# Self attention over groups of 16 positions: scores masked by a product of TensorE, or by a multiply and a sum on VectorE

## The chip, the cores and the metric

One core of a Trainium2 chip runs the whole kernel in one launch. The time is device microseconds of that core, the median of several executions. Three executions of the kernel before took 3096.48, 3085.84 and 3078.64 us; their median is 3085.84 us.

## The reference, cut to what matters

The kernel is a decoder layer with three parts, each followed by a residual and a layer norm: self attention, cross attention over a context of 1024 rows, and a mixture of experts. Only the first is touched. Its input `x` has shape (8, 512, 256); the first axis is the sequence and the second the batch, so that attention runs over 8 positions, for each of 512 columns of the batch and 16 heads:

```python
s, b, _ = inputs.shape                      # 8, 512
kv = inputs @ Wkv + bkv
k, v = jnp.split(kv, 2, axis=-1)
q = inputs @ Wq + bq                        # all to (s, b, 16, 64)
attn = jnp.einsum('sbhd,tbhd->bhst', q, k) * SCALE
attn = jax.nn.softmax(attn, axis=-1)
attn_vec = jnp.einsum('bhst,tbhd->sbhd', attn, v)
return attn_vec.reshape(s, b, H * HD) @ Wp + bp
```

## The kernel before, in words

**Tiles.** The batch is cut into 8 chunks (CH) of 4 tiles (TT), and a tile is 16 batch columns (BI) times 8 positions: 128 rows, in partition order position times 16 plus column. For one tile and one head the kernel multiplies all 128 queries with all 128 keys. Of such a 128 x 128 block only the entries with equal batch column count, which is one in each group of 16 keys: eight for a query, one for each position.

**Picking the entries (before).** A constant `mneg` holds 0 where row and column are of the same batch column and -1e30 elsewhere, in bf16. For each PSUM bank of scores (four heads, 512 columns), `scores` first multiplies `mneg` with four identities side by side (`ident4`) to write the mask into the bank (L325), and then adds the four heads' scores on top (L331). VectorE's `compact_scores` takes the maximum over each group of 16 (L502), which leaves the one entry that counts, and writes 128 x 32 numbers for the bank into `Sc`. After the four banks of a tile it takes the maximum over positions (L510) and subtracts it (L511). ScalarE takes the exponent (L421), VectorE normalises (`normalise`, L516 to L518), and GpSimd spreads the 8 probabilities back to 128 columns by multiplying with `same16`, a pattern of ones and zeros of 128 x 16 (L273). TensorE transposes the spread probabilities (L353), ScalarE copies them out (L435), and TensorE multiplies with the values (L369). ScalarE and VectorE split that result in a high and a low part (L444, L524: `lo_of_o`), TensorE projects it (L390), and VectorE adds the residual (`residual`, L534 to L541) and writes the norm (`norm`, L547).

**The banks.** PSUM has eight banks. `Slots` hands four of them in turn to the transposed input, the 24 projections of a chunk (n = 0 to 7 keys, 8 to 15 queries, 16 to 23 values, two for each tile) and the scores ("s", t, q); the other four go in turn to the transposed probabilities ("pt", t, q), the attention outputs ("o", t, k) and the projected outputs ("y", t). Each bank has a counter of fills and one of drains. TensorE waits for the drain of the bank's last user (`wait_free`). In this order

- the four banks of scores of tile 0 are those of projections 12 to 15, which ScalarE drains into `QT` (L425);
- projections 16 to 19 take the four banks of scores of tile 0, and the scores of tile 1 the banks of projections 16 to 19, which VectorE drains into `V` (L493, function `values`);
- the fourth bank of transposed probabilities of tile 1 is that of y of tile 0, and the fourth one of tile 2 is that of y of tile 1; `residual` drains it with L534.

**The order of TensorE** in a chunk (`chunk`) is written out: projections 5 to 15, scores of tile 0, projections 16 to 19, scores of tile 1, projections 20 to 23. Then, for each tile t: transposes of the probabilities, half of the scores of tile t+2, the product with the values, the other half of the scores of t+2, the projection y. For tiles 2 and 3 the next chunk's input transposes (L294) and its projections 0 to 4 stand where the scores were.

**The order of VectorE**: keys 5 to 7; for tiles 0 and 1 `compact_scores(t)`, one bank of values, `normalise(t)`, three banks of values. Then for each tile t: `residual(t - 1)`, `compact_scores(t + 2)` of two banks, `lo_of_o(t)`, `norm(t - 1)`, `compact_scores(t + 2)` of the other two, `normalise(t + 2)`. The projection y of tile t waits for `lo_of_o(t)`. A `link` is an instruction followed by a wait for its own end.

```python
for q in parts:
    key = ("s", t, q)
    wait_free(pe, key, c)
    pe.matmul(bank(key), mneg[:, :], ident4[:, :, :].rearrange("p a b -> p (a b)"),
              start=True, stop=True)
```

Of the kernel before, what the change touches and what calls it, by code (L numbers as in the profile page):

```python
# [20 lines left out]
P = 128  # L21
F32 = mybir.dt.float32
F32R = mybir.dt.float32r
BF16 = mybir.dt.bfloat16
U32 = mybir.dt.uint32
ALU = mybir.AluOpType
ACT = mybir.ActivationFunctionType
AX = mybir.AxisListType
EPS = 1e-5

S, B, D = 8, 512, 256
# [79 lines left out]
def self_attention(nc, x, Wkv, bkv, Wq, bq, Wp, bp, x1_dram, ident, identb, raw, loaded, load_next, clear):  # L111
# [1 line left out]


    CH, TT, BI = 8, 4, 16
    BIG = 1e30
    with ExitStack() as ctx:
        def sb(name, shape, dt=F32):
            return ctx.enter_context(nc.sbuf_tensor(name, shape, dt))

        def sem(name):
            return ctx.enter_context(nc.semaphore(name))
# [4 lines left out]
        wp = [sb(f"a_wp_{n}", [P, PAIRS * D], F32R) for n in "hl"]  # L127
        weights = Weights(nc, ctx, "a_w", raw, loaded, (wk, wv, wq, wp))

        mneg = sb("a_mneg", [P, P], BF16)  # L130
        ident4 = sb("a_ident4", [P, 4, P], BF16)
        same16 = sb("a_same16", [P, BI])
        bq_sb = sb("a_bq", [P, PAIRS])
        bk_sb = sb("a_bk", [P, PAIRS])
# [6 lines left out]
        KT = sb("a_KT", [P, PAIRS, TT * P])  # L141
        V = sb("a_V", [P, TT, INNER])
        Sc = sb("a_Sc", [P, 2, H, S])
# [26 lines left out]
        slots = Slots(order)  # L170
        filled = [sem(f"a_filled{i}") for i in range(8)]
        drained = [sem(f"a_drained{i}") for i in range(8)]
        consts = sem("a_consts")
# [18 lines left out]
        def wait_filled(eng, key, c):  # L192
            eng.wait_ge(filled[slots.slot(key)], slots.filled(key, c))

        def wait_free(eng, key, c):
            eng.wait_ge(drained[slots.slot(key)], slots.free(key, c))

        def bank(key):
            return ps[:, slots.slot(key), :]

        with nc.Block() as block:
# [39 lines left out]

            @block.gpsimd
            def _(pool):
                pool.memset(mneg[:, :], -BIG).then_inc(consts, 1)
                pool.memset(same16[:, :], 0.0).then_inc(consts, 1)
                pool.memset(mhalf[:, :], -0.5).then_inc(consts, 1)
                pool.wait_ge(consts, 3)
                k = 3
                for a in range(-(S - 1), S):
                    pool.affine_select(out=mneg[:, :], in_=mneg[:, :], compare_op=ALU.not_equal, fill=0.0,  # L250
                                       base=-BI * a, pattern=[[-1, P]], channel_multiplier=1).then_inc(consts, 1)
                    k += 1
                    pool.wait_ge(consts, k)
                for a in range(S):
                    pool.affine_select(out=same16[:, :], in_=same16[:, :], compare_op=ALU.not_equal, fill=1.0,
                                       base=-BI * a, pattern=[[-1, BI]], channel_multiplier=1).then_inc(consts, 1)
                    k += 1
                    pool.wait_ge(consts, k)
                for a in range(4):
                    pool.tensor_copy(ident4[:, a, :], identb[:, :]).then_inc(consts, 1)  # L260
                pool.wait_ge(consts_in, 64)
                with pool.Fori(0, CH // 2) as i:
                    for half in range(2):
                        c = 2 * i + half
                        wait_filled(pool, ("x", 1), c)
                        for t in range(TT):
                            pool.tensor_tensor(xt[:, half, t], xt[:, half, t], bp_sb[:, :], ALU.add
                                               ).then_inc(biased, 1)
                        for t in range(TT):
                            pool.wait_ge(probs, c * TT + t + 1)  # L270
                            if t:
                                wait_filled(pool, ("pt", t - 1, 3), c)
                            pool.tensor_tensor(  # L273
                                Pe[:, :, :].rearrange("p h (t b) -> p (h t) b", b=BI),
                                Sc[:, t % 2].rearrange("p h t -> p (h t)").unsqueeze(2).broadcast_to([P, H * S, BI]),
                                same16[:, :].unsqueeze(1).broadcast_to([P, H * S, BI]), ALU.mult
                            ).then_inc(spread, 1)
                            if t:
                                pool.wait_ge(var_ready, c * TT + t)
                                pool.tensor_tensor(rs[:, :], ve[:, :], mhalf[:, 0:1], ALU.pow).then_inc(rstd_ready, 1)  # L280
                        pool.wait_ge(var_ready, c * TT + TT)
                        pool.tensor_tensor(rs[:, :], ve[:, :], mhalf[:, 0:1], ALU.pow).then_inc(rstd_ready, 1)

            def fill(key, mm):
                mm.then_inc(filled[slots.slot(key)], 1)
# [34 lines left out]
            def scores(pe, c, t, parts):  # L320

                for q in parts:
                    key = ("s", t, q)
                    wait_free(pe, key, c)
                    pe.matmul(bank(key), mneg[:, :], ident4[:, :, :].rearrange("p a b -> p (a b)"),  # L325
                              start=True, stop=True)
                for q0 in parts[::2]:
                    for a in range(4):
                        for hh in range(2):
                            key, pair, own = ("s", t, q0 + hh), 2 * q0 + a, slice(hh * HD, (hh + 1) * HD)  # L330
                            mm = pe.matmul(bank(key)[:, a * P:(a + 1) * P], QT[own, pair, t * P:(t + 1) * P],  # L331
                                           KT[own, pair, t * P:(t + 1) * P], start=False, stop=True,
                                           skip_group_check=True)
                            if a == 3:
                                fill(key, mm)

# [57 lines left out]
            @block.tensor  # L394
            def _(pe):
                turn_x(pe, 0, 0, 1)
                for n in range(EARLY):
                    project(pe, 0, n)
                pe.wait_ge(consts, 3 + 15 + 8 + 4)
                with pe.Fori(0, CH // 2) as i:  # L400
                    for half in range(2):
                        chunk(pe, i, 2 * i + half, half)
# [45 lines left out]

            @block.vector
            def _(dve):  # L450
                LINKS = 5 * TT
                def x_lo(c):
                    for k in range(KD):
                        dve.wait_ge(xh, c * KD + k + 1)
# [11 lines left out]
                weights.split_lo(dve, 0)  # L466
                x_lo(0)
                dve.wait_ge(consts_in, 64)
                weights.split_lo(dve, 1)
                keys(0, 0)  # L470
                keys(0, 1)
# [6 lines left out]
                with dve.Fori(0, CH // 2) as i:  # L478
                    for half in range(2):
                        c = 2 * i + half  # L480
                        made = [0]

                        def link(ins):

                            made[0] += 1
                            ins.then_inc(dchain, 1)
                            dve.wait_ge(dchain, c * LINKS + made[0])

# [7 lines left out]

                        def compact_scores(t, parts=range(4)):

                            for q in parts:
                                key = ("s", t, q)  # L500
                                wait_filled(dve, key, c)
                                ins = dve.tensor_reduce(Sc[:, t % 2, 4 * q:4 * q + 4, :].rearrange("p h t -> p (h t)"),  # L502
                                                        bank(key).rearrange("p (a b) -> p a b", b=BI), AX.X, ALU.max)
                                if q < 3:
                                    ins.then_inc(drained[slots.slot(key)], 1)
                            if parts[-1] < 3:
                                return
                            ins.then_inc(drained[slots.slot(key)], 1)
                            dve.wait_ge(drained[slots.slot(key)], slots.drained(key, c))
                            link(dve.tensor_reduce(mx[:, :], Sc[:, t % 2], AX.X, ALU.max))  # L510
                            dve.tensor_tensor(Sc[:, t % 2], Sc[:, t % 2], mx[:, :].unsqueeze(2).broadcast_to([P, H, S]),  # L511
                                              ALU.subtract).then_inc(compact, 1)
# [63 lines left out]
                        norm(TT - 1)  # L576
                        assert made[0] == LINKS


def cross_attention(nc, x1_dram, context, cos, sin, lg, lb, cg, cb, bo, x2_dram, ident, identr, raw, loaded):  # L580
# [8 lines left out]
    with ExitStack() as ctx:  # L589
# [158 lines left out]
        with nc.Block() as block:  # L748
# [352 lines left out]
            def _(dve):  # L1101
                LINKS = 2 * CT + 2
                made = [0]

                def link(ins, b):

                    made[0] += 1
                    ins.then_inc(dchain, 1)
                    dve.wait_ge(dchain, b * LINKS + made[0])

# [60 lines left out]
                with dve.Fori(0, S) as b:  # L1171
# [118 lines left out]
                    for t in range(NT):  # L1290
                        normalise(t, x1[:, t, :], x1[:, t, :], out_ready)
                assert made[0] == LINKS + 2, (made[0], LINKS)

# [796 lines left out]
```

## Time and profile before

| | before |
|---|---|
| median of three executions, us | 3085.84 |
| span of the profiled execution, us (the page has no other time for it) | 3086.7 |
| TensorE matmul busy, us (share) | 2854.9 (92%) |
| VectorE busy, us (share) | 2202.9 (71%) |
| ScalarE busy, us (share) | 1436.9 (47%) |
| GpSimd busy, us (share) | 1584.6 (51%) |
| mean granted TensorE clock | 0.981 |

The span runs from the first to the last instruction. A share is an average over three stages with different limits; self attention is the first, and its last matmul starts at 628.28 us. Durations of matmuls overlap: in a row of several, the pitch is what one costs, and the last one's duration is what the reader of its result waits.

### The profile page before, as it was taken

To read this page: it belongs to the slowest core of one execution; us is meant where nothing else is said; L and a number is where in the kernel's file an instruction comes from. 1 tells how busy PE (TensorE), PEld (TensorE's weight loads), DVE (VectorE), ACT (ScalarE), POOL (GpSimd) and SP (SyncE) were. 2 spreads that over 40 slices of the span, in tenths; PEclk is the share of its full clock that TensorE was granted. 3 is DMA by queue.
4 is the path that set the end of the run, shared out by engine and by line. 5 is a ranking of instruction groups with operands and counts; after the bars stand their busy time and mean duration, and the time that the engine had idled before them with its cause. 6 is when DMAs were issued, how large, how long until landed. Compare 5 with 4: busy or idle time off the path is not lost. (4 is left out here: it accounts for less than half of the span.)

```text
span 3086.7 us, 52104 instructions
## 1 busy us (share of the span) xinstructions
PE 2854.9 (92%) x17208; PEld 1957.5 (63%) x17256; DVE 2202.9 (71%) x3447; ACT 1436.9 (47%) x2079; POOL 1584.6 (51%) x1053
## 2 busy tenths in 40 slices
PE   8999999969999999999999999999999969899996
PEld 6888888853554554554554455455455359899996
DVE  4555555568778778778778777877877874588876
ACT  2223222244554554654554554554554532455555
POOL 3222222227547546546546655655645616577775
PEclk9999999979999999999999999999999989999998
DMA  9000000020010010010010010010010033487776
GB/s 264 17 16 15 16 15 16 15 65 11 11 43 11 15 39 11 15 42 8 15 43 8 14 43 8 14 43 7 14 46 8 11 106 141 144 221 217 218 214 187
DMA packets 145591, 182.42 MB, mean 59 GB/s; under 512 B 17040, under 2 KB 107408, under 8 KB 145296
## 3 DMA queue, kind: packets, MB, share of 16 engines
q1 hardware_dynamic: 120992, 149.51, 15.8%
q0 software_dynamic: 14304, 18.75, 3.7%
q10 hardware_dynamic: 10000, 10.38, 1.4%
q8 instruction: 166, 2.72, 0.4%
q14 instruction: 129, 1.06, 0.1%
HBM read 115.92 MB, written 45.90 MB: 52 GB/s over the span
## 5 line engine op out<-in xcount | busy, mean ns | idle before, releaser
L826 POOL TENSOR_SCALAR raw<-raw 128x1024 f32<-128x1024 f32 x416 | 684.6, 1646 | 189.7 <-ACT raw L1081 169.2
L1081 ACT ACTIVATE raw<-b_ps 128x1024 f32<-128x1024 f32 x416 | 410.7, 1021 | 362.1 <-PE b_ps L855 314.1
L968 PE MATMUL b_ps<-raw 128*64 128x512 f32 x1664 | 423.9, 612 | 57.1 <-POOL raw L826 57.1
L1232 DVE TENSOR_TENSOR b_acc<-b_acc,raw 128x1024 f32<-128x1024 f32 x304 | 399.3, 1314 | 89.8 <-POOL raw L826 80.3
L812 POOL TENSOR_TENSOR b_knat<-raw,b_knat 128x512 fp32r<-128x512 f32 x128 | 165.2, 1291 | 398.4 <-ACT b_knat L1035 398.4
L847 PE MATMUL b_ps<-b_QH,b_KT 128*128 128x512 f32 x1024 | 322.4, 427 | 14.1 <-ACT raw L1081 8.4
L847 PEld LDWEIGHTS b_ps<-b_QH,b_KT 128*128 128x128 f32 x1024 | 167.6, 188 | 242.0 <-issue 155.7
L1692 PE MATMUL c_ps<-c_xT_l,c_w_h 128*128 128x256 f32 x1504 | 307.7, 288 | 8.0 <-DVEq L1934 4.7
L968 PEld LDWEIGHTS b_ps<-raw 128*64 128x64 f32 x1664 | 95.6, 136 | 277.3 <-POOL raw L826 160.7
L1692 PEld LDWEIGHTS c_ps<-c_xT_l,c_w_h 128*128 128x128 f32 x1504 | 245.3, 193 | 14.2 <-DVEq L1934 7.4
L1205 DVE RECIPROCAL b_r<-b_ps 128x128 f32<-128x128 f32 x256 | 239.2, 945 | 16.4 <-PE b_ps L875 14.9
L273 POOL TENSOR_TENSOR a_Pe<-a_Sc,a_same 128x2048 f32<-128x2048 f32 x32 | 117.7, 3680 | 230.3 <-DVE a_Sc L518 157.2
L1571 POOL TENSOR_TENSOR c_w_l<-c_raw,c_w_h 128x1024 fp32r<-128x1024 f32 x82 | 167.5, 2060 | 55.7 <-ACT c_w_h L1743 55.6
L855 PE MATMUL b_ps<-b_QL,b_KT 64*128 64x512 f32 x1024 | 188.0, 445 | 0.0
L502 DVE TENSOR_REDUCE a_Sc<-a_ps 128x32 f32<-128x512 f32 x128 | 80.9, 685 | 149.0 <-PE a_ps L331 149.0
L826 POOL TENSOR_SCALAR b_fifth<-b_fifth 128x1024 f32<-128x1024 f32 x96 | 137.1, 1428 | 81.3 <-ACT b_fifth L1081 76.9
L1692 PE MATMUL c_ps<-c_xT_l,c_w_l 128*128 128x256 f32 x624 | 177.4, 284 | 0.0
L1593 POOL DMA_INDIRECT c_ys<-c_yr,c_goal_u x78 | 123.6, 1585 | 82.6 <-DMA c_ys<-c_yr,c_goal_u 69.5
L1766 ACT ACTIVATE c_hT_h<-c_hid 128x512 fp32r<-128x512 f32 x110 | 69.5, 632 | 206.3 <-DVE c_hid L1932 206.2
L1135 DVE TENSOR_TENSOR raw<-b_ps,b_cos 128x512 f32<-128x512 f32 x129 | 88.9, 689 | 93.2 <-PE b_ps L891 88.4
L1055 ACT ACTIVATE b_KT<-b_ps 128x512 fp32r<-128x512 f32 x256 | 138.6, 599 | 33.1 <-PE b_ps L927 33.1
L1836 DVE TENSOR_TENSOR c_w_l<-c_raw,c_w_h 128x1024 fp32r<-128x1024 f32 (+1 forms) x82 | 129.7, 1581 | 24.3 <-ACT c_w_h L1743 24.2
(262 smaller groups left out, 7070.2 us busy)
## 6 DMA issues: line engine op xcount, KB each, us to landing
c_raw<-in_L_ffn_W_dram SPq DMA_DIRECT2D x117, 512.0 KB, 6.3
b_QH<-b_QH SPq DMA_DIRECT2D x128, 128.0 KB, 2.4
xs<-zeros ACTq DMA_DIRECT2D x1, 10140.0 KB, 55.3
c_xg<-xs SPq DMA_DIRECT2D x39, 260.0 KB, 7.5
b_rows<-in_ctx_dram SPq DMA_DIRECT2D x9, 1024.0 KB, 7.8
a_xt<-in_x_dram SPq DMA_DIRECT2D x72, 64.0 KB, 2.2
b_rows<-x SPq DMA_DIRECT2D x9, 512.0 KB, 7.0
x<-a_x1t SPq DMA_DIRECT2D x64, 64.0 KB, 1.9
```

Source lines behind the costliest of these rows:

```text
L812: pool.tensor_tensor(nat[:, :, 1:3, :], krot[:, t % 2, :].rearrange("p (q a n) -> p q a n", a=2, n=HD), nat[:, :, 0::3, :].bitcast(F32), A ...
L826: pool.tensor_scalar(pr, pr, HI, LO, ALU.min, ALU.max).then_inc(clipped, 1)
L847: pe.matmul(bank(key, hh), KT[:, 2 * p + hh, t * P:(t + 1) * P], QH[:, n % 2, hh, :], start=True, stop=False)
L855: mm = pe.matmul(bank(key, hh), KT[own, 2 * p + hh, t * P:(t + 1) * P], QL[own, n % 2, :], start=False, stop=True)
L968: mm = pe.matmul(bank(key)[hh * HD:(hh + 1) * HD, :], V[:, t, (2 * p + hh) * HD:(2 * p + hh + 1) * HD], place(unit(p, j, a))[:, hh * B:(hh ...
L1055: drain(key, act.activation(KT[:, 4 * a:4 * a + 4, t * P:(t + 1) * P], bank(key).rearrange("p (h n) -> p h n", n=P), ACT.Copy))
L1081: ins = act.activation(place(unit(p, j, a)), both(key), ACT.Exp, scale=SCALE)
L1205: ins = dve.reciprocal(r[:, a * P:(a + 1) * P], bank(key)[:, a * P:(a + 1) * P])
L1232: dve.tensor_tensor(total, total, pr, ALU.add).then_inc(acc_ready, 1)
L1571: pool.tensor_tensor(WS[m][n % 2][1][:, cols], raw[:, n % 2, m, cols], WS[m][n % 2][0][:, cols].bitcast(F32), ALU.subtract).then_inc(w_rea ...
L1692: mm = pe.matmul(ps[:, 2 * s + m, (hb % 2) * T:(hb % 2 + 1) * T], lhsT, rhs, start=(a == 0), stop=(a == 3 * KD - 1))
L1836: dve.tensor_tensor(WS[m][n % 2][1][:, cols], raw[:, n % 2, m, cols], WS[m][n % 2][0][:, cols].bitcast(F32), ALU.subtract).then_inc(w_read ...
```

## The change

No mask product: `mneg`, its 15 GpSimd selections, `ident4` and its four copies go, and so does the wait of TensorE for them. The first product of each head starts its own accumulation. `compact_scores` works on pairs of banks: it multiplies each bank by `same16`, repeated over the groups, into a new tile `own` (which frees the bank), waits for the second product, and sums each group of 16 over both banks in one reduction of 1024 numbers, with a link. VectorE waits once, at the start, for `same16`.

```diff
-        mneg = sb("a_mneg", [P, P], BF16)
-        ident4 = sb("a_ident4", [P, 4, P], BF16)
+        own = sb("a_own", [P, 2, 512])
...
-                pool.memset(mneg[:, :], -BIG).then_inc(consts, 1)
...
-                for a in range(-(S - 1), S):
-                    pool.affine_select(out=mneg[:, :], in_=mneg[:, :], compare_op=ALU.not_equal, fill=0.0,
-                                       base=-BI * a, pattern=[[-1, P]], channel_multiplier=1).then_inc(consts, 1)
...
-                for a in range(4):
-                    pool.tensor_copy(ident4[:, a, :], identb[:, :]).then_inc(consts, 1)
...
                 for q in parts:
                     key = ("s", t, q)
                     wait_free(pe, key, c)
-                    pe.matmul(bank(key), mneg[:, :], ident4[:, :, :].rearrange("p a b -> p (a b)"),
-                              start=True, stop=True)
...
                             mm = pe.matmul(bank(key)[:, a * P:(a + 1) * P], QT[own, pair, t * P:(t + 1) * P],
-                                           KT[own, pair, t * P:(t + 1) * P], start=False, stop=True,
-                                           skip_group_check=True)
+                                           KT[own, pair, t * P:(t + 1) * P], start=True, stop=True)
...
-                pe.wait_ge(consts, 3 + 15 + 8 + 4)
...
-                LINKS = 5 * TT
+                LINKS = 7 * TT
...
                 dve.wait_ge(consts_in, 64)
+                dve.wait_ge(consts, 2 + S)
...
-                            for q in parts:
-                                key = ("s", t, q)
-                                wait_filled(dve, key, c)
-                                ins = dve.tensor_reduce(Sc[:, t % 2, 4 * q:4 * q + 4, :].rearrange("p h t -> p (h t)"),
-                                                        bank(key).rearrange("p (a b) -> p a b", b=BI), AX.X, ALU.max)
-                                if q < 3:
-                                    ins.then_inc(drained[slots.slot(key)], 1)
+                            for q0 in parts[::2]:
+                                for a in range(2):
+                                    key = ("s", t, q0 + a)
+                                    wait_filled(dve, key, c)
+                                    dve.tensor_tensor(own[:, a, :].rearrange("p (h b) -> p h b", b=BI),
+                                                      bank(key).rearrange("p (h b) -> p h b", b=BI),
+                                                      same16[:, :].unsqueeze(1).broadcast_to([P, 512 // BI, BI]), ALU.mult
+                                                      ).then_inc(drained[slots.slot(key)], 1)
+                                dve.wait_ge(drained[slots.slot(key)], slots.drained(key, c))
+                                link(dve.tensor_reduce(Sc[:, t % 2, 4 * q0:4 * q0 + 8, :].rearrange("p h t -> p (h t)"),
+                                                       own[:, :, :].rearrange("p a (h b) -> p (a h) b", b=BI), AX.X, ALU.add))
                             if parts[-1] < 3:
                                 return
-                            ins.then_inc(drained[slots.slot(key)], 1)
-                            dve.wait_ge(drained[slots.slot(key)], slots.drained(key, c))
```

## Rows read from the trace of the kernel before

**Rows 1.** Busy time in a stretch: us, each engine (instructions), granted clock, DMA share, GB/s
```profile
400.00:450.00 50.00, 49.36 (x355) 40.38 (x360) 24.37 (x52) 11.77 (x21) 12.74 (x9) 1.00 0.10 22
```
**Rows 2.** Costliest groups by line, 0 to 700 us: busy us, mean ns, idle before
```profile
L325 PE MATMUL a_ps<-a_ident,a_mneg 128*128 128x512 bf16 x80 | 27.9, 382 | 6.4 <-issue 2.5
...
L502 DVE TENSOR_REDUCE a_Sc<-a_ps 128x32 f32<-128x512 f32 x128 | 80.9, 685 | 149.0 <-PE a_ps L331 149.0
```
**Rows 3.** Timeline of TensorE's weight loads in one chunk: start, us, instruction, idle before
```profile
419.45 0.10 PEld L325 LDWEIGHTS a_ps<-a_ident,a_mneg 128*128 128x128 bf16 x1 [0.61 <-ACT a_QT L425]
...
428.41 0.10 PEld L325 LDWEIGHTS a_ps<-a_ident,a_mneg 128*128 128x128 bf16 x1 [0.62 <-DVE a_V L493]
```
**Rows 4.** Timeline of TensorE's matmuls in the same chunk
```profile
419.78 2.06 PE L331 MATMUL a_ps<-a_KT,a_QT 64*128 64x128 f32 x32
421.76 0.49 PE L317 MATMUL a_ps<-a_wv_h,a_xT_h 128*128 128x512 f32 x1
...
427.23 0.40 PE L317 MATMUL a_ps<-a_wv_h,a_xT_l 128*128 128x512 f32 x1
...
428.73 2.06 PE L331 MATMUL a_ps<-a_KT,a_QT 64*128 64x128 f32 x32
...
436.42 1.91 PE L353 MATMUL a_ps<-ident,a_Pe 128*128 128x128 f32 x16
...
438.69 1.16 PE L331 MATMUL a_ps<-a_KT,a_QT 64*128 64x128 f32 x16
...
443.31 0.38 PE L390 MATMUL a_ps<-a_wp_h,a_OT_h 128*128 128x256 f32 x1
...
446.26 1.91 PE L353 MATMUL a_ps<-ident,a_Pe 128*128 128x128 f32 x16
...
457.84 1.04 PE L294 MATMUL a_ps<-ident,a_xt 128*128 128x128 f32 x8
```
**Rows 5.** Timeline of VectorE in the same chunk
```profile
420.97 2.48 DVE L502 TENSOR_REDUCE a_Sc<-a_ps 128x32 f32<-128x512 f32 x4 [12.75 <-PE a_ps L331]
423.49 0.29 DVE L510 TENSOR_REDUCE a_mx<-a_Sc 128x16 f32<-128x128 f32 x1
...
424.02 0.68 DVE L493 TENSOR_TENSOR a_V<-a_ps,a_bv 128x512 f32<-128x512 f32 x1
...
425.42 0.69 DVE L493 TENSOR_TENSOR a_V<-a_ps,a_bv 128x512 f32<-128x512 f32 x1
...
427.66 0.69 DVE L493 TENSOR_TENSOR a_V<-a_ps,a_bv 128x512 f32<-128x512 f32 x1 [0.71 <-PE a_ps L317]
...
441.56 0.69 DVE L524 TENSOR_TENSOR a_OT_l<-a_ps,a_OT_h 128x512 fp32r<-128x512 f32 x1 [0.38 <-ACT a_OT_h L444]
442.48 0.69 DVE L524 TENSOR_TENSOR a_OT_l<-a_ps,a_OT_h 128x512 fp32r<-128x512 f32 x1 [0.23 <-ACT a_OT_h L444]
...
444.74 0.29 DVE L510 TENSOR_REDUCE a_mx<-a_Sc 128x16 f32<-128x128 f32 x1
...
446.55 0.42 DVE L534 TENSOR_TENSOR a_y<-a_ps,a_xt 128x256 f32<-128x256 f32 x1
```
**Rows 6.** Timeline of GpSimd, the spreading of tile 0's probabilities
```profile
425.59 3.69 POOL L273 TENSOR_TENSOR a_Pe<-a_Sc,a_same 128x2048 f32<-128x2048 f32 x1 [17.45 <-DVE a_Sc L518]
```
**Rows 7.** Groups by line and shape: reductions of VectorE that read SBUF
```profile
L1876 DVE TENSOR_REDUCE c_posf<-c_prod 128x32 f32<-128x256 f32 x2 | 0.8, 420 | 0.1
...
L1885 DVE TENSOR_REDUCE c_owner<-c_passed 128x39 f32<-128x312 f32 x1 | 0.5, 478 | 0.0
```
**Rows 8.** Busy time in short stretches, columns as in rows 1
```profile
628.00:629.00 1.00, 0.55 (x5) 0.35 (x3) 0.41 (x1) 0.00 (x0) 0.00 (x0) 1.00 0.00 0
...
630.00:631.00 1.00, 0.00 (x0) 0.00 (x0) 0.34 (x1) 0.00 (x0) 0.55 (x1) 0.97 0.00 0
...
2498.00:2500.00 2.00, 2.00 (x9) 1.33 (x9) 0.76 (x2) 1.19 (x2) 0.00 (x0) 0.50 1.07 372
2500.00:2502.00 2.00, 2.00 (x10) 0.99 (x9) 0.62 (x1) 0.26 (x1) 0.00 (x0) 0.64 1.05 388
```

More of the change, by code:

```diff
@@ L115, in self_attention @@
     CH, TT, BI = 8, 4, 16
-    BIG = 1e30
     with ExitStack() as ctx:
@@ L243, in _ @@
             def _(pool):
-                pool.memset(mneg[:, :], -BIG).then_inc(consts, 1)
                 pool.memset(same16[:, :], 0.0).then_inc(consts, 1)
                 pool.memset(mhalf[:, :], -0.5).then_inc(consts, 1)
-                pool.wait_ge(consts, 3)
-                k = 3
-                for a in range(-(S - 1), S):
-                    pool.affine_select(out=mneg[:, :], in_=mneg[:, :], compare_op=ALU.not_equal, fill=0.0,
-                                       base=-BI * a, pattern=[[-1, P]], channel_multiplier=1).then_inc(consts, 1)
-                    k += 1
-                    pool.wait_ge(consts, k)
+                pool.wait_ge(consts, 2)
+                k = 2
                 for a in range(S):
```

## The prediction

> **What bounds the kernel now.** I read the busy times by stretch first. In self attention TensorE is busy 49.36 of 50 us, VectorE 24.37 [rows 1]: TensorE sets the pace, and the change takes work from it. The grouped lines give the sizes: 128 mask products (80 of them recorded; 382 ns is the duration of one, its pitch is shorter) and 128 reductions of 685 ns, in front of which VectorE stood idle for 149.0 us [rows 2]. By these averages a gain of some 20 us lies ready, with idle time enough on VectorE. The timelines of one chunk say where the idle time lies, and that is what decides, so the sum is made along TensorE's order in one chunk, times 8 chunks.
>
> **What the masks cost.** Scores of tile 0 wait until ScalarE has drained projection 15 into QT, those of tile 1 until VectorE has drained projection 19 into V: the fourth mask's weights wait 0.61 and 0.62 us for just this [rows 3]. The first three masks run inside that wait, and only the fourth is on the path: 419.45 to 419.78, 0.33 us; 428.41 to 428.73, 0.32 us [rows 3, 4]. In tiles 2 and 3 nothing is waited for. The 16 transposes from 436.42 have a pitch of 0.109 us (1.91 less a last duration of about 0.27, over 15), so end their issue at 438.17; the next scores start at 438.69 [rows 4]. A pair of masks costs 0.52 us, four pairs a chunk. If all of it came back: 0.33 + 0.32 + 4 x 0.52 = 2.7 us a chunk.
>
> **What VectorE gets.** For two banks, before: two reductions at a pitch of (2.48 - 0.68) / 3 = 0.60 us [rows 5]. After: two multiplies, PSUM and SBUF in, 128x512. The value additions have that form and take 0.68 or 0.69 us [rows 5], and I take 0.60 from one to the next, as for reductions (upper bound 0.69, end to start). One of them ran wholly inside a spreading of GpSimd and was no longer [rows 5, 6], so I add nothing for GpSimd. Then a wait for the product, 0.04 us by the gap between the fourth reduction's end and L510 [rows 5]. Then the reduction of 1024 numbers from SBUF, a size that the trace lacks. Two smaller ones took 420 ns for 256 and 478 ns for 312 [rows 7], 1.04 ns an element: 0.420 + 768 x 0.00104 = 1.22 us. Bounds: 0.68 us if it went at twice the rate, 1.37 us for two of today's 512. I take 1.22, as the rows' slope is straight, then 0.04 for the link. A pair takes 0.60 + 0.69 + 0.04 + 1.22 + 0.04 = 2.59 us instead of 1.20.
>
> The Trainium skill, "VectorE: DVE Perf Modes", its section on the fixed extra latency of SBUF sources, gives 58 cycles plus one for each element at 0.96 GHz, an estimate of 1.13 us for this reduction. By it the whole sum would be some 4 us smaller.
>
> **Tiles 0 and 1, first part.** Call T the start of tile 0's scores. It comes 0.33 us earlier: -0.33. The pitch of a score product is 0.062 us (32 in 421.76 - 419.78 [rows 4]); the first bank is read 1.19 us after T (420.97 [rows 5]). Multiplies at T+1.19 and 1.79, end 2.48; reduction 2.52 to 3.74; multiplies 3.78 and 4.38, end 5.07; reduction 5.11 to 6.33; L510 at 6.37. From L510 to the first value addition 0.53 us, from that to the second, over the sums of the softmax, 1.40 (423.49, 424.02, 425.42 [rows 5]): additions at 6.90, 8.30, 8.90, 9.50, the last ending at T+10.19. TensorE has been through projections 16 to 19 by T+7.7 (427.23 + 0.23 [rows 4]): projection 18 needs its bank at T+4.8 and has it at 4.46, so nothing is late there. Scores of tile 1 start 0.05 us after the last addition, at T+10.24, not at 428.73, T+8.95 [rows 4]: **+1.29**, the fourth mask's 0.32 already returned. This is the wait that replaces the mask: 2.5 us of idle TensorE.
>
> **The rest of the chunk.** Call T1 the start of tile 1's scores. Transposes start at T1+7.69 (436.42 [rows 4]) as before; values are all in V only by T1+10.19, but the next two banks of scores need those of projections 20 and 21, free by 8.99. So these scores start at T1+9.44, 0.52 earlier than before. Multiplies 10.63 and 11.23, reduction 11.96 to 13.18. Only then comes `lo_of_o`. Its input from ScalarE is there by T1+12.3 (before, 441.56 - 438.69 = 2.87 us behind the scores [rows 4, 5]), so L524 starts at 13.22 and, 0.92 later as in the rows [rows 5], at 14.14; end 14.83. Projection y starts at 14.9; before, at 443.31, T1+14.58 [rows 4]: 0.3 us later, although TensorE could be there at 13.6. VectorE, two multiplies and a reduction later, is at 17.61; from L510 to residual's L534 take 1.81 (444.74 to 446.55 [rows 5]), so that y's bank is drained at 19.88. The transposes of tile 1 start at 14.9 + 2.95 = 17.85, and the fourth bank, after 12 transposes at 19.16, is that of y: it waits to 19.93. Transposes end at 20.47; before, 446.26 + 1.75, T1+19.28 [rows 4]. The next tile repeats it from there, with `norm` in between: multiplies 21.66, reduction to 24.2, L524 to 25.86, y at 25.9, transposes of tile 2 from 28.86, L534 done at 31.16, transposes end at 31.75. Then come the input transposes (457.84 before, T1+29.11 [rows 4]): **+2.64**. Behind them VectorE has no scores to reduce, and I count the rest of the chunk as before. The spreads of GpSimd, 3.69 us each [rows 6], follow `residual` and its power, and end 3 us ahead of their transposes: hidden, while they have that cover.
>
> At the start of the kernel TensorE's and VectorE's new or dropped waits for constants cost nothing: VectorE needs `same16`, the third group of GpSimd's first work, which the change makes shorter, in front of its second weight split; inputs from memory come later. I put both at 0.
>
> **Sum.** (-0.33 + 1.29 + 2.64) x 8 = 3.60 x 8 = +28.8 us. With the multiplies at 0.69 it is +35, with the reduction at 0.68 about +2.
>
> **The clock.** After self attention's last matmul, at 628.55, the granted clock fell from 1.00 to 0.50 (2.4 to 1.2 GHz) near 630.97, some 2.4 us later [rows 8]; back under work from 2498 it rose at about 2501.3, after 3.3 us at the half [rows 8]. The new 2.5 us wait of each chunk is of that length. A fall costs half of 3.3, 1.7 us. I take 2 falls in 8, bounds 0 and 8: +3.4 us, up to +13.6. The Trainium skill, "TensorE: Matmul & The Clock Gate", Part 1, ties the clock to how busy the engine has lately been, which is a rule against this change. [...]
>
> Profiled execution: 3086.7 + 28.8 + 3.4 = 3118.9 us, against its span. The median of before is 0.9 us below that span, so I forecast **3118 us**.
>
> **The rivals.**
> - **The gain comes back whole**: VectorE's 149.0 us of waiting [rows 2] hides the 45 us of longer pairs, 3086.7 - 8 x 2.7 = 3065 us. For it speaks the 49% of VectorE [rows 1]. Against it, most of the idle lies before tile 0's scores (12.75 us in one wait [rows 5]), where nothing can be done ahead. It decides if V and L524 are done before TensorE asks: V at T+7.7 instead of 10.2, so pairs of 1.3 us. Chance 0.04.
> - **The reduction from SBUF runs at twice the rate**, 0.68 us: V is done at T+9.1, L524 ahead of y, about 0.2 us a chunk, 3088 us. The slope between the two rows [rows 7] speaks against it. Chance 0.07. The same page of the skill has, in its perf-mode tier table, a single rate for this instruction; rows 7 agree.
> - **The clock falls at every long wait**: 28.8 + 13.6, 3128 us; if also at the 1.3 us waits for L524, up to 3138. Chance 0.14.
> - **VectorE is slower still**, with multiplies blocked by GpSimd's spreading, or a stall at the loop's end from its longer program: 3140 us or more. No row shows it. Chance 0.05.
> - **The forecast**, 0.70.
>
> **Numbers.** About 0.5%, 15 us, can be told from no change. Slower by more: forecast and the two slower rivals, 0.89, less 0.02 for a smaller sum. Within: 0.08. Faster: 0.05. The range must hold the forecast with its bounds (+25 to +35) and the fallen clock, and the scatter of the executions shown, 9 us each way: 3100 to 3138.
>
> **What the changed profile would show.** Right: L325 gone; multiplies near 0.69 us, reductions of 1024 near 1.22 us; TensorE waiting for L493 about 2.4 us a chunk, for L524 1.3 us and for L534 0.8 us, twice each; self attention's last matmul some 30 us later; VectorE's wait for L331 smaller. Wrong: a self attention that ends earlier; a reduction under 1 us; scores of tile 1 starting less than 9.5 us after tile 0's; or granted clock below 1.00 in many chunks. A difference behind self attention would be something I have not thought of.

## The result

| | before | changed |
|---|---|---|
| median, us | 3084.06 | 3119.57 |
| lowest to highest, us | 3078.64 to 3096.48 | 3113.84 to 3121.59 |
| span of the profiled execution, us | 3086.7 | 3118.0 |
| its own time, us | not given | 3119.77 |
| self attention's last matmul starts, us | 628.3 | 667.3 |

The changed kernel is slower: ratio 1.0113, 95% interval 1.0092 to 1.0133. 3118 us were forecast. That it came so close is in part luck, as the last row shows: self attention grew by 39.0 us, not by 32.2, and the span only by 31.3.

Where the other 8 us went can be read from the three stages. In all thirteen profiled kernels of this study the code of cross attention and the experts is the same. Yet from cross attention's first transpose of rows to its last it took 1803.3 to 1820.6 us, and from there to the end of the span 615.4 to 633.1 us; before 626.4, changed 615.9. Single spans thus scatter by some 10 us for reasons outside the change, which were not looked into. Below, the start of self attention's last matmul is the measure ("last matmul"), and the medians stand beside it. It comes from one profiled execution of each kernel. What repeats is steady: from tile 0's scores to tile 1's, the eight chunks of a kernel agree within 0.02 us. What scatters are the loop's three turns, 1.3 to 1.9 us each, and with them the last matmul by something under 1 us, which is an estimate from these turns.

### The profile page after: what moved, and what is told of

Same layout as the page of the kernel before. It is cut to its first block and busy times, and to the rows that moved or that the text cites. A ratio compares the mean times of both kernels' runs of the same rounds, so it can differ in the third digit from the quotient of the medians.

```text
span 3118.0 us, 52069 instructions
## 1 busy us (share of the span) xinstructions
PE 2839.2 (91%) x17128; PEld 1954.3 (63%) x17128; DVE 2282.3 (73%) x3511; ACT 1437.7 (46%) x2079; POOL 1580.0 (51%) x1033
## 3 DMA queue, kind: packets, MB, share of 16 engines
q14 instruction: 130, 1.06, 0.1%
## 5 line engine op out<-in xcount | busy, mean ns | idle before, releaser
L490 DVE TENSOR_TENSOR a_own<-a_ps,a_same 128x512 f32<-128x512 f32 x128 | 82.4, 685 | 127.2 <-PE a_ps L319 123.5
```

## The profile after

Groups by line over the first 720 us, two of the changed kernel (busy us, mean ns, idle before):

```profile
L490 DVE TENSOR_TENSOR a_own<-a_ps,a_same 128x512 f32<-128x512 f32 x128 | 82.4, 685 | 127.2 <-PE a_ps L319 123.5 <-DVE a_OT_l L513 1.8
L495 DVE TENSOR_REDUCE a_Sc<-a_own 128x64 f32<-128x1024 f32 x64 | 78.1, 1220 | 2.2
```

The multiply takes 685 ns, as long as the maximum it replaces [rows 2], and the sum of 1024 numbers 1220 ns: the line through the two smaller reductions [rows 7] gave 1.22 us. By the VectorE row in the table of the TRN2 errata section of the Trainium skill's "VectorE: DVE Perf Modes" it would have been 1.13 us, an estimate. The same section notes under its table that this row comes out too low, by a measured fixed term of about 150 cycles in place of 58; with 150 the estimate is 1.22 us, and the trace agrees with that.

What TensorE waited for in self attention (us in total, times, longest). Before, the same list has no wait for the low part or for y's bank, and the one for V, 0.62 us, stood at a mask [rows 3]:

```profile
PE a_ps L377 <- DVE a_OT_l L513: 22.1, 16, 1.4
PE a_ps L319 <- DVE a_V L480: 20.2, 8, 2.5
PE a_ps L340 <- DVE a_y L523: 12.4, 16, 1.0
PE a_ps L319 <- ACT a_QT L411: 7.0, 8, 0.9
```

L480 is the value addition, L513 the low part of the outputs, L523 the addition that drains y's bank. There is one wait for V in each chunk, 2.5 us, and two for each of the others. The 8 waits of 0.9 us for projection 15 were there before too, with three mask products inside them. The timelines of TensorE show each wait in its place, for the chunk of [rows 4]:

```profile
444.34 2.06 PE L319 MATMUL a_ps<-a_KT,a_QT 64*128 64x128 f32 x32 [0.87 <-ACT a_QT L411]
...
454.70 2.06 PE L319 MATMUL a_ps<-a_KT,a_QT 64*128 64x128 f32 x32 [2.52 <-DVE a_V L480]
...
462.40 1.91 PE L340 MATMUL a_ps<-ident,a_Pe 128*128 128x128 f32 x16
...
469.77 0.39 PE L377 MATMUL a_ps<-a_wp_h,a_OT_h 128*128 128x256 f32 x1 [1.39 <-DVE a_OT_l L513]
...
472.71 1.47 PE L340 MATMUL a_ps<-ident,a_Pe 128*128 128x128 f32 x12
474.79 0.66 PE L340 MATMUL a_ps<-ident,a_Pe 128*128 128x128 f32 x4 [0.61 <-DVE a_y L523]
...
486.76 1.04 PE L284 MATMUL a_ps<-ident,a_xt 128*128 128x128 f32 x8
```

Tile 1's scores start 10.36 us behind tile 0's (forecast 10.24, before 8.95), and the input transposes 32.06 us behind tile 1's scores (31.75; before 29.11). In between, 12 of 16 transposes run and the last four wait for y's bank: a row that a profile shows as "x12", gap, "x4" is a queue stopped in its middle by one bank.

VectorE at the start of the first tile step:

```profile
465.43 1.29 DVE L490 TENSOR_TENSOR a_own<-a_ps,a_same 128x512 f32<-128x512 f32 x2 [0.50 <-PE a_ps L319]
466.75 1.22 DVE L495 TENSOR_REDUCE a_Sc<-a_own 128x64 f32<-128x1024 f32 x1
468.10 0.69 DVE L513 TENSOR_TENSOR a_OT_l<-a_ps,a_OT_h 128x512 fp32r<-128x512 f32 x1
```

Before, L524 waited 0.38 us for ScalarE [rows 5]; here its input has been ready since 467.07, when ScalarE's copy ended, and it waits for the reduction in front of it on its own engine, which a profile writes as no idle time at all.

The clock, in short stretches of the first chunk, behind the wait for V that ends at 53.36 (columns as in rows 1):

```profile
53.00:54.00 1.00, 0.64 (x8) 0.67 (x10) 0.21 (x1) 0.00 (x0) 1.00 (x1) 0.85 1.08 385
54.00:55.00 1.00, 1.00 (x14) 1.00 (x13) 0.00 (x0) 0.00 (x0) 1.00 (x1) 0.50 1.11 370
...
57.00:58.00 1.00, 1.00 (x5) 0.82 (x6) 0.88 (x2) 0.00 (x0) 0.00 (x0) 0.95 1.09 379
```

Within half a microsecond of the end of the wait for V the granted clock falls from 1.00 to 0.50 (2.4 to 1.2 GHz), and it stays there for 3.4 us. It does so in four of the eight chunks, 0, 2, 4 and 6 (at 53.7, 214.1, 374.6 and 535.0 us); in the last of them it fell 0.5 us before the wait was over. Self attention before has no fall.

## The experiments

Each stands on the changed kernel unless it says otherwise.

**masks_out_only**, on the kernel before. It leaves out the masks, so the maxima run over all entries.

```diff
                     wait_free(pe, key, c)
-                    pe.matmul(bank(key), mneg[:, :], ident4[:, :, :].rearrange("p a b -> p (a b)"),
-                              start=True, stop=True)
...
-                                           KT[own, pair, t * P:(t + 1) * P], start=False, stop=True,
-                                           skip_group_check=True)
+                                           KT[own, pair, t * P:(t + 1) * P], start=True, stop=True)
```

> The kernel before without its mask products; VectorE still takes the maximum over each group of 16, which is now a maximum over the queries' products with 16 keys of other batch columns too, so the output is another one. It prices what TensorE alone has to gain. My theory: only the fourth mask of tiles 0 and 1 (0.33 us each) and the four pairs of tiles 2 and 3 (0.52 us each) are on the path, 2.7 us a chunk, so self attention's last matmul starts near 607 us instead of 628.3, and the time is near 3063 us. Rival (all 128 masks were on the path, at 0.26 us each): 33 us less, last matmul near 595 us. Rival (y already waits for VectorE's low parts, L524, so that the second pair of each tile gives nothing): 1.7 us a chunk, last matmul near 615 us.

Last matmul 619.9 us, median 3069.98 against 3088.2 (ratio 0.9935, 0.9912 to 0.9958). Mine and the first rival are wrong; the last is nearest. TensorE's waits:

```profile
PE a_ps L329 <- DVE a_V L490: 7.0, 8, 0.9
PE a_ps L387 <- DVE a_OT_l L521: 6.1, 16, 0.4
```

y now waits 0.4 us for the low part: the second mask pair of a tile had been running in the time that VectorE needs for it. The gain is 8.4 us, or 11.8 without the two falls of the clock that this profile has (1.7 us each, below): 1.5 us a chunk, not 2.7.

**vector_part_only**: the mask products and their constants come back in front of the scores, VectorE as changed.

```diff
                     wait_free(pe, key, c)
+                    pe.matmul(bank(key), mneg[:, :], ident4[:, :, :].rearrange("p a b -> p (a b)"),
+                              start=True, stop=True)
...
-                                           KT[own, pair, t * P:(t + 1) * P], start=True, stop=True)
+                                           KT[own, pair, t * P:(t + 1) * P], start=False, stop=True,
+                                           skip_group_check=True)
```

> The changed kernel with the mask products put back in front of the scores: VectorE's new work alone (a masked entry times zero is zero, so the output stays the reference's). My theory: the first three masks of tiles 0 and 1 hide in the waits, the fourth adds 0.33 us twice, and in tiles 2 and 3 the first pair of masks delays VectorE's chain by 0.52 us a tile while the second hides in the wait for L524: 0.66 + 1.04 = 1.7 us a chunk above the changed kernel, self attention's last matmul near 681 us, time near 3133 us. Rival (VectorE's work costs what it costs, and masks cost their full 4.2 us a chunk, 0.26 x 16): last matmul near 700 us.

Last matmul 675.4 us, with one fall; median 3133.05, ratio 1.0148 (1.0109 to 1.0186). The waits say where the masks are: for the value additions 13.4 us in 24 pieces instead of 20.2 in 8, and for the low part 13.5 instead of 22.1. Without the falls it is 673.7 against 660.6: 1.6 us a chunk, 1.7 expected. So once VectorE's chain is the longer one, the masks cost as little as they gave: 16 of them, 1.6 us.

**half_the_sum** (sums 8 of each 16):

```diff
-   own[:, :, :].rearrange("p a (h b) -> p (a h) b", b=BI), AX.X, ALU.add))
+   own[:, :, :].rearrange("p a (h b) -> p (a h) b", b=BI)[:, :, 0:8], AX.X, ALU.add))
```

> The changed kernel, but the reduction sums only the first 8 numbers of each group of 16 (half of the sum is left out). The instruction count, the waits and the banks stay; only its duration falls, by the slope of 1.04 ns an element from 1.22 to about 0.69 us. My theory (the length of VectorE's chain sets the time): V is done 1.06 us sooner a chunk, L524 0.5 us sooner in each tile step, the clock no longer falls as the wait for V is 1.4 us: 3 us a chunk less and four falls (7 us) less, self attention's last matmul near 636 us, time near 3090 us. Rival (the number of instructions and links costs, not the elements): above 655 us. Rival (the multiply in front is what is slow): above 650 us.

Last matmul 635.9 us, no fall, median 3091.69 against 3088.2 (1.0008, 0.9989 to 1.0027). The reduction took 686 ns for 512 numbers from SBUF:

```profile
L495 DVE TENSOR_REDUCE a_Sc<-a_own 128x64 f32<-128x512 f32 x64 | 43.9, 686 | 2.2
```

The same number of instructions and links, 0.53 us less in each reduction: 31 us less, 6.7 of them the clock. Tile 1's scores start 1.06 us sooner behind tile 0's, which is two reductions' worth, and the input transposes 2.13 us sooner behind those, which is four. The length of VectorE's chain in elements is the cause, not the count of instructions.

**filled_wait** (identity products into tile 1's banks as they come free):

```diff
                     wait_free(pe, key, c)
+                    if t == 1 and q < 3:
+                        for a in range(4):
+                            pe.matmul(bank(key)[:, a * P:(a + 1) * P], identb[:, :], identb[:, :], start=True, stop=True)
```

> The changed kernel, and TensorE writes four products of 128 columns of the bf16 identity into each of the first three banks of tile 1's scores as they come free, which the scores then overwrite. It fills the 2.5 us wait for V without adding to VectorE's work. My theory: the four falls of the clock (chunks 0, 2, 4, 6 of the profile) come from that wait; with it broken up none is left, and self attention's last matmul comes 4 x 1.7 = 7 us earlier, near 660.5 us, time near 3113 us. Rival (the falls come from the waits for L524 and L523 in the tile steps, or from the sum of waits): falls stay, last matmul near 667 us.

Last matmul 662.2 us, no fall left at V and one at 186 us, where the loop turns and TensorE had waited 1.76 us for its next instruction; median 3117.4 (ratio 1.008, 1.0046 to 1.0113). From tile 0's scores to those of the next chunk, chunks 0, 2 and 4 take 78.43, 78.48 and 78.43 us here, and 80.12, 80.15 and 80.17 in the changed kernel, where they have the fall: one costs 1.7 us. In chunk 6, where it began before the wait was over, it cost 1.5 (78.46 and 79.94). All four are counted as 6.7 us together in this text, which is 0.1 too much. Useless products put into a wait made the kernel's stage 5 us shorter; the median fell by 2.2 us, too little to tell.

**waits_by_pair**:

```diff
-                for q in parts:
-                    key = ("s", t, q)
-                    wait_free(pe, key, c)
                 for q0 in parts[::2]:
+                    for q in (q0, q0 + 1):
+                        wait_free(pe, ("s", t, q), c)
```

> The changed kernel, but TensorE waits for the banks of a tile's scores pair by pair instead of for all four first. Arithmetic and VectorE's order are unchanged. My theory (in tiles 0 and 1 a wait for the last bank's drain is what TensorE pays): tile 0's scores start 1.0 us sooner, since they need not wait for projection 15; tile 1's first pair waits for the second value addition (T+9.0) instead of the fourth (T+10.2), its second pair for the fourth. 2.1 us a chunk less, the long wait in two pieces and so no falls of the clock (7 us): self attention's last matmul near 643.5 us instead of 667.3, time near 3096 us. Rival (VectorE is the bound everywhere and only its sum of work counts): V's additions end when they did, less than 1 us a chunk, last matmul above 652 us.

Last matmul 647.1 us, no fall, median 3098.64 (1.0052, 1.0033 to 1.0071). 20.2 us less, of which 6.7 are the clock: 1.7 us a chunk for 2.1 expected. The wait for projection 15 is gone and the one for V is down to 10.5 us. The rival is out.

**values_first**: for tile 0 `values(range(16, 20))` comes straight behind the two reductions, then maximum, subtraction and `normalise(0)`.

```diff
                             compact_scores(t)
+                            if t == 0:
+                                values(range(16, 20))
+                                less_max(0)
+                                normalise(0)
+                                continue
```

(`less_max` is the maximum and the subtraction, taken out of `compact_scores` for tile 0.)

> The changed kernel, with tile 0's maximum over positions, subtraction and normalisation moved behind its four value additions on VectorE. Same work in another order. My theory (what TensorE waits for is V, not VectorE's work as such): V is done at T+8.9 instead of T+10.2, tile 1's scores start there, less some 0.3 us because its first multiply then finds VectorE still in the softmax: 1.1 us a chunk, and a wait of 1.2 us lets the clock stand: last matmul near 651.5 us, time near 3104 us. Rival (the delayed softmax delays GpSimd's spread and so the transposes): no gain, last matmul at 667 us or later. Rival (the falls come from elsewhere): near 658 us.

Last matmul 654.1 us, no fall, median 3105.64 (1.0063, 1.0038 to 1.0088). 13.2 us less, 6.5 of them in the order and 6.7 in the clock; 15.8 were expected. The wait for V is 1.3 us. Nothing of VectorE's work was removed.

**low_part_early**: `lo_of_o(t)` is called between the multiplies and the reduction of `compact_scores(t + 2, (0, 1))`.

```diff
-                                compact_scores(t + 2, (0, 1))
+                                compact_scores(t + 2, (0, 1), lambda: lo_of_o(t))
...
-                            lo_of_o(t)
+                            if t + 2 >= TT:
+                                lo_of_o(t)
```

> The changed kernel; in tile steps 0 and 1 the low part of the outputs (lo_of_o, L513 of the changed kernel) stands between the two multiplies and the reduction, not behind it. It takes the 1.4 us wait of projection y for L513 away, and nothing from VectorE's work. My theory (in these steps VectorE's chain up to the addition that drains y's bank, L523, is the bound): the wait for L513 falls from 22 us in total to some 7, the one for L523 grows from 12 to some 27, and self attention's last matmul stays within 3 us of 667.3 (less up to 7 us if the clock falls less often). Rival (the wait for L513 is what costs): last matmul near 650 us.

Last matmul 683.3 us, median 3130.26 (1.0141, 1.0113 to 1.0169): later than any theory had it. The wait for the low part (L377) went down as expected, and the one for y's bank (L340) grew to 32.2 us, 27 expected:

```profile
PE a_ps L340 <- DVE a_y L525: 32.2, 16, 2.2
...
PE a_ps L377 <- DVE a_OT_l L515: 6.1, 16, 0.4
```

What was not expected is the clock: the wait for the bank is 1.9 us in the first step of a chunk and 2.1 to 2.2 in the second, and the profile has 13 falls, 8 of them within 1.5 us behind the end of these second waits, 4 at V and 1 at the loop's turn. Less 13 x 1.7 it is 661 us, as is the changed kernel less its four: the two waits are one shortage of VectorE's time, and moving the low part alone only says which one pays.

**low_part_and_drain_early**: in addition L523 in front of maximum, subtraction and `normalise(t + 2)`.

```diff
                             if parts[-1] < 3:
                                 return
+                            if t >= 2:
+                                add_x(t - 2)
```

(`add_x` is L523 with its wait, taken out of `residual`.)

> As low_part_early, and the addition that drains y's bank (L523) moved in front of the maximum, the subtraction and the normalisation of tile t+2. Same work on VectorE. My theory (a wait that VectorE's order alone decides): both waits shrink to 0.4 us or less a step, 2.5 us a chunk, last matmul near 647 us, time near 3100 us. Rival (VectorE is full in these steps, so that order gives little): last matmul above 658 us.

Last matmul 659.5 us with four falls, median 3108.75 (1.0069, 1.0042 to 1.0097). The waits for L513 and L523 went from 34.5 to 11.7 us, but 9.0 us for the next chunk's low part of x and 3.1 us for ScalarE's copies are new. Without the falls it is 652.8 against 660.6: 1.0 us a chunk, not 2.5. The rival has it with 659.5 us (above 658), though the order gave something. In the first of these tile steps VectorE is busy for 8.75 of 10.53 us (462.47 to 473.00), and what it stands idle is in pieces of 0.15 to 0.4 us, most of them waits for ScalarE or for its own last result: nearly full, but not quite.

**all_orders_without_mask**: this one with waits_by_pair.

> low_part_and_drain_early together with waits_by_pair: the whole change, no mask product, with both orders mended. My theory (the two savings lie in different parts of a chunk and add): last matmul near 627 us, time near 3086 us, no different from before and above tile0_without_mask (619.5 us). Rival (the savings share VectorE's time, so they don't add): last matmul above 635 us. Rival (the clock, undisturbed, and shorter scores bring it below before): below 620 us.

Last matmul 638.5 us, no fall, median 3090.31 against 3083.84 (1.0020, 1.0007 to 1.0033). Without falls the changed kernel's 660.6 less 13.5 for the waits and 7.8 for the orders would be 639.3, so they add. The number is the first rival's all the same (above 635): it took the second saving at its forecast, and that had come out at less than half. With the orders mended the change costs 0.2% instead of 1.1%.

**before_by_pair**, on the kernel before.

```diff
-                for q in parts:
-                    key = ("s", t, q)
-                    wait_free(pe, key, c)
-                    pe.matmul(bank(key), mneg[:, :], ident4[:, :, :].rearrange("p a b -> p (a b)"),
-                              start=True, stop=True)
                 for q0 in parts[::2]:
+                    for q in (q0, q0 + 1):
+                        wait_free(pe, ("s", t, q), c)
+                        pe.matmul(bank(("s", t, q)), mneg[:, :], ident4[:, :, :].rearrange("p a b -> p (a b)"),
+                                  start=True, stop=True)
```

> The kernel before, but TensorE takes waits and mask products of a tile's scores pair by pair: in tiles 0 and 1 the masks then no longer hide in a wait for the last bank, but the wait goes. My theory: 4 masks and 32 products take 3.0 us, against 3.25 us from the end of the last projection to the end of the scores today, for both tiles: 0.45 us a chunk, last matmul near 624.7 us instead of 628.3, time 4 us below before, not to be told from it. Rival (the masks cost more in the open than the wait did): later than 629 us.

Last matmul 628.7 us, ratio 0.9991 (0.9973 to 1.0009): nothing. In the first chunk four masks and 32 products take 3.27 us from the end of the last projection's issue to the start of the next one (42.12 to 45.39), and 3.25 before (41.89 to 45.14): masks in the open cost what the wait did, and the 3.0 us that I had added up was too little.

**tile0_without_mask**, on the kernel before: multiply and sum for tile 0 alone (`compact_scores(0)` is that of the changed kernel), TensorE's waits by pair, and tile 0's softmax on VectorE behind its value additions.

```diff
+                for q0 in parts[::2]:
+                    for q in (q0, q0 + 1):
+                        wait_free(pe, ("s", t, q), c)
+                        if t:
+                            pe.matmul(bank(("s", t, q)), mneg[:, :], ident4[:, :, :].rearrange("p a b -> p (a b)"),
+                                      start=True, stop=True)
...
+                        compact_scores(0)
+                        values(range(16, 20))
+                        compact_scores(1, (0, 1))
+                        less_max(0)
+                        normalise(0)
+                        compact_scores(1, (2, 3))
```

> A mixture: tile 0 of each chunk by the multiply and sum of the changed kernel, without a mask product; tiles 1 to 3 with masks and maxima as before; TensorE's waits by pair; on VectorE tile 0's softmax behind its value additions and tile 1's first two maxima. My theory (VectorE has the time for it where it is idle in front of tile 0, and TensorE's wait for projection 15 goes): tile 0's scores start 1.26 us sooner, V is done at T+8.9, tile 1's scores end 0.3 us sooner relative to T: 1.55 us a chunk below before, last matmul near 616 us, time near 3073 us, below both kernels. Rival (the new work on VectorE delays tile 1's banks or GpSimd's spread of tile 0, which has only 0.15 us left in front of its transposes): last matmul at 628 us or later.

Last matmul 619.5 us, median 3072.08 against 3087.78: ratio 0.9958, 0.9941 to 0.9976. It beats both kernels; 616 us were forecast. TensorE's timeline in the sixth chunk, then VectorE's:

```profile
412.84 0.40 PE L317 MATMUL a_ps<-a_xT_h,a_wq_l 128*128 128x512 f32 x1
413.17 2.10 PE L331 MATMUL a_ps<-a_KT,a_QT 64*128 64x128 f32 x32
...
421.14 0.38 PE L326 MATMUL a_ps<-a_ident,a_mneg 128*128 128x512 bf16 x1
...
414.37 1.29 DVE L505 TENSOR_TENSOR a_own<-a_ps,a_same 128x512 f32<-128x512 f32 x2 [11.58 <-PE a_ps L331]
...
419.70 2.48 DVE L494 TENSOR_TENSOR a_V<-a_ps,a_bv 128x512 f32<-128x512 f32 x4
```

No wait of TensorE stands in these rows. Tile 0's scores start 0.33 us behind the start of the last projection's last product, without mask and without the 0.9 us for projection 15. In the kernel before it was 1.50 us, from this row to 419.78 [rows 4]:

```profile
418.28 0.40 PE L317 MATMUL a_ps<-a_xT_h,a_wq_l 128*128 128x512 f32 x1
```

That is the whole gain of 1.1 us a chunk: from there to projection 20 it takes 11.0 us as before, where 0.3 less were forecast. VectorE's longer work for tile 0 does not fall into its idle 11.6 us, which end as tile 0's first bank is ready. It runs while TensorE is busy with projections 16 to 19, and the second value addition, the one that tile 1's first pair waits for, ends at 420.99 by the pitch of this row, before the mask starts at 421.14. Three things were changed at once here. Waits by pair alone gave nothing (before_by_pair); what VectorE's new order alone would give to the kernel before was not run. So multiply and sum cost 1.1% in all four tiles as they stood, 0.2% with the orders mended, and with one tile alone and its order mended the kernel gains 0.4%.

## Why the prediction was right, and where it was not

The mechanism held: VectorE's chain, and not TensorE's work, sets the pace where the forecast said, the waits for V, the low part and y's bank appeared at 2.5, 1.4 and 0.6 to 1.0 us (2.4, 1.3 and 0.8 forecast), and most terms came out a little low.

- **The wait that replaces the mask** (+1.29 forecast) is there and measures +1.41 a chunk, and values_first and waits_by_pair, which change only who waits for what, take most of it away: the distance is 9.1 and 9.2 us there, 8.95 before. VectorE's idle 149 us could not help, because most of it, 12.75 us a chunk, lay in front of the chain.
- **The tile steps** (+2.64) measure +2.95 to the input transposes. half_the_sum shows that both parts scale with the reduction, whose 1.22 us was right. Each hand-over added a few hundredths to a tenth of a microsecond more than counted, 0.4 us in these two terms together. By chunk, a chunk without a fall is 3.8 to 4.6 us longer than before.
- **The earlier start of tile 0** (-0.33) measures -0.23: the scores' own weights and start had stood behind the mask.
- **What the masks cost, 2.7 us a chunk if all came back**, was wrong: 1.5. The second pair of a tile was counted as on the path, and it runs while VectorE makes the low part. This did not enter the sum, in which y waits for VectorE anyway, but the first rival's 3065 us hung on it.
- **The clock**: 2 falls taken, 4 measured, three of 1.7 us as priced and one of 1.5. The prediction had named a clock below 1.00 in many chunks as a sign against itself; half of them show it. Its reading of rows 8 was coarse: the clock's own record has the fall at 630.93 and the rise at 2501.44, and TensorE had been busy for 0.71 of the 2 us in front of 2498 already. That the price came out at 1.7 us all the same is some luck. That these four come from the wait for V is shown by filled_wait, and waits_by_pair, values_first and half_the_sum, which shorten it to 1.3 to 1.5 us, have none there either. The Trainium skill's rule in "TensorE: Matmul & The Clock Gate", Part 1, ties the clock to how busy the engine has been. The traces agree in direction. That it fell in the chunks 0, 2, 4 and 6 of the changed kernel and in 0 to 3 of low_part_and_drain_early is what the runs show, and what picks them was not tested.
- **The sum**: 3.60 us a chunk forecast. Without falls it measures (39.0 - 6.7) / 8 = 4.0, so self attention's growth was underestimated by 3.5 us from hand-overs and 3.3 us from the clock. The median grew by 35.5 us, the forecast meant 32 and landed 1.6 us off; self attention missed by 6.8 us, so the smaller miss is luck.

## What to carry to other kernels

A product on the engine that sets the pace costs nothing where it runs inside a wait, as three of the four masks of tiles 0 and 1 did here: look at what ends the wait in front of it before counting it as saved. Before work is moved to an engine with idle time, ask where that time lies, and in which order the engine does its work; here all four tiles lost 1.1%, or 0.2% with the orders mended, and one tile in four gained 0.4%. Where a change opens a wait on TensorE as long as those below that met a fall, add the clock to its price, and see whether waiting pair by pair would break it up.

## What was not expected of the hardware

At waits of TensorE of 1.8 to 2.5 us, or up to 1.5 us behind their end, the granted clock went from 1.00 to 0.50, in some repetitions and not in others: at 4 of 8 waits of 2.5 us in the changed kernel, at all 8 of 2.1 to 2.2 us in low_part_early, and once or twice where the loop turns and the next instruction came after 1.8 to 1.9 us (masks_out_only at 175 and 325 us, filled_wait at 186, vector_part_only at 191, low_part_early at 356). None came at the 8 waits of 1.9 us in low_part_early, and none at all in waits_by_pair and values_first, whose longest waits are 1.4 us and whose turns took 1.3 to 1.7. The kernel before turns its loop in 1.4 to 1.8 us and has no fall, so the length of a wait alone does not decide it. And the expert stage, untouched, took between 615.4 and 633.1 us from one profiled execution to the next.
